# A graph network with two expert layers on one core: an earlier first product, and two pieces of VectorE's work moved to POOL

**Trace summary.** One profiled execution on the slowest core, in us unless ns is written; L12 is line 12 of the kernel. 1 busy time (PEld: TensorE's weight loads), 2 busy tenths in 40 slices (PEclk: granted clock), 3 DMA queues, 4 the chain that ended last, 5 costly groups with the idle time before them and its releaser, 6 DMA issues.

```text
span 2673.5 us, 37572 instructions
## 1 busy us (share of the span) xinstructions
PE 1942.5 (73%) x10213; PEld 1484.5 (56%) x10213; DVE 1544.3 (58%) x4921; ACT 920.2 (34%) x2031; POOL 1399.1 (52%) x1413
## 2 busy tenths in 40 slices
PE   7999766666665699996366666666466666676799
PEld 5888644444443699996244444444344444444477
DVE  5200134343436755556368787788468787888744
ACT  4444499995002244443221111111311111112522
POOL 1100277777770233442477777771477777772233
PEclk9999877777777799998778788888778888788899
DMA  5544577775333799996455555551455555551000
GB/s 210 202 192 189 201 240 243 240 237 191 104 104 106 237 351 351 353 346 226 144 159 174 158 174 166 166 173 33 141 159 173 158 172 160 171 173 38 1 25 25
DMA packets 206434, 472.17 MB, mean 177 GB/s; under 512 B 33181, under 2 KB 99959, under 8 KB 199763
## 3 DMA queue, kind: packets, MB, share of 16 engines
q0 software_dynamic: 63424, 179.09, 23.1%
q1 hardware_dynamic: 111986, 188.65, 19.7%
q10 hardware_dynamic: 30816, 101.99, 10.7%
HBM read 365.49 MB, written 104.92 MB: 176 GB/s over the span
## 4 chain that ended last, share of the span: by engine, by line
PE 35%; POOL 34%; issue 14%; DVE 10%; DMA 4%; ACT 1%; DVEq 1%; POOLq 1%; SPq 0%; ACTq 0%
POOL arena L1474 20%; POOL arena L784 13%; PE banks L422 10%; PE banks L1267 9%; PE banks L1279 3%; DMA arena<-ht,srcT 2%; PE banks L1583 2%; PE banks L1433 1%; PE banks L1584 1%; PE banks L2175 1%; DVE arena L1756 1%; PE banks L2177 1%; PE banks L2176 1%; DVE arena L1672 1%; DVE bns L227 1%
## 5 line engine op out<-in xcount | busy, mean ns | idle before, releaser
L1474 POOL DMA_INDIRECT arena<-ht,srcT x784 | 787.2, 1004 | 312.1 <-issue 233.8
L784 POOL DMA_INDIRECT arena<-tr,idx1T x392 | 374.8, 956 | 327.0 <-DMA tr<-arena 207.9
L812 PE MATMUL banks<-arena 128*128 x884 | 326.9, 527 | 178.8 <-SPq L791 170.9
L1583 PE MATMUL banks<-arena,XT 128*128 128x264 f32 x884 | 376.1, 515 | 102.9 <-DVE arena L1756 84.8
L812 PEld LDWEIGHTS banks<-arena 128*128 128x128 f32 x884 | 214.6, 260 | 290.9 <-issue 256.6
L1584 PE MATMUL banks<-arena,XT 128*128 128x264 f32 x884 | 336.1, 469 | 0.0
L1756 DVE TENSOR_TENSOR arena<-arena,nrmT 128x528 f32<-128x528 f32 x442 | 309.2, 702 | 20.3 <-ACT nrmT L1530 19.0
L1583 PEld LDWEIGHTS banks<-arena,XT 128*128 128x128 f32 x884 | 188.5, 240 | 201.3 <-DVE arena L1756 133.4
L422 PE MATMUL banks<-parts 128*128 128x512 f32 x1200 | 275.0, 391 | 4.7 <-DVE parts L382 4.7
L835 DVE TENSOR_TENSOR X<-X,banks 128x256 f32 x221 | 91.4, 414 | 312.9 <-PE banks L812 312.1
L422 PEld LDWEIGHTS banks<-parts 128*128 128x128 f32 x1200 | 226.1, 189 | 52.2 <-issue 5.3
(11 more groups left out here) (370 smaller groups left out, 3024.9 us busy)
## 6 DMA issues: line engine op xcount, KB each, us to landing
arena<-in_L_ffn_w_dram SPq DMA_DIRECT2D x192, 512.0 KB, 6.1
tr<-arena SPq DMA_DIRECT2D x50, 1024.0 KB, 3.8
XT<-otd ACTq DMA_DIRECT2D x52, 512.0 KB, 4.4
arena<-ohd ACTq DMA_DIRECT2D x52, 512.0 KB, 5.7
arena<-dld ACTq DMA_DIRECT2D x28, 512.0 KB, 4.8
otd<-arena ACTq DMA_DIRECT2D x28, 512.0 KB, 4.5
ohd<-arena ACTq DMA_DIRECT2D x28, 512.0 KB, 3.1
arena<-ht,srcT POOLq DMA_INDIRECT x784
```

The costliest lines, as they stand in the source:

```text
L784: pool.indirect_dma_start(Gr[:, o:o + D], None, TR, bass.IndirectOffsetOnAxis(ap=idx1T[:, q:q + 1], axis=0)).then_inc(d_g[b % NG], 16)
L812: mm = ten.matmul(B[n][:, 0:D], OHr[:, n, h, :], Gr[:, h * D:][:, bass.ds(o, D)], start=(h == 0), stop=(h == 1))
L1474: pool.indirect_dma_start(Gall[:, o:o + ROW], None, HT[L], bass.IndirectOffsetOnAxis(ap=srcT[:, q:q + 1], axis=0)).then_inc(d_g[b % NG], 16)
L1583: ten.matmul(B[n][:, 0:MSG], OH[b][:, 2 * j, :], WG[:, j, 0, :], start=True, stop=False)
```

**Old kernel.**

| what | value |
| --- | --- |
| median of 3 runs | 2677.5 us (2675.18 to 2677.88) |
| profiled execution, its own time | 2675.26 us |
| its span | 2673.5 us |
| busy: PE / DVE / POOL / ACT | 73% / 58% / 52% / 34% |
| first group of x landed (chain of waits: 0.81 + 4.52) | 5.33 us |
| last relation product ends (chain: 124.81 + 185.00) | 309.81 us |
| combine begins on DVE | 1245.51 us |
| division between the attention layers begins on DVE | 1856.92 us |

**Reference program.**

```python
x = x + relational_gnn(layernorm(x))     # 3125 nodes, 50000 edges, 16 relations, 256 features
x = x + moe(layernorm(x))                # 16 experts, the best 2 of each node
x = x + gat(layernorm(x))                # two attention layers, 8 heads of 32, elu between
x = x + shared_and_gated_mlp(layernorm(x))

# relational_gnn
transformed = einsum('ni,rio->rno', h, weight)          # weight: 16 x 256 x 256
out = segment_sum(transformed[rel_type, src] * norm, dst)

# the end of moe, for each node: sum over its two choices of weight * expert output

# gat
h = gat_conv(x, W1, ..., b1)
h = elu(h)
out = gat_conv(h, W2, ..., b2)
```

**Modification.** The first group of x is loaded ahead of the weights, the other groups behind them. Five tiles are turned before the first product, with the weight casts between their copies; each of the other 20 is turned behind one product group, 5 in each of the tiles 1 to 4. The table steps come three tiles later. In the combine POOL multiplies and adds the first choice, and VectorE adds the second. In the second attention layer the first group is split in two and three tiles, and POOL adds the bias.

```diff
+        def turned0(i):
+            return B[6 + i % 2]
...
+        def dve_norm0(g):
+            vec.wait_ge(d_x[g], 32 if g == NGR - 1 else 16)
+            tiles = range(g * GT, g * GT + GT)
...
+            vec.wait_ge(sq_ok, MV[LN0] // GT + g + 1)
...
+        def pe_norm0(i):
+            ten.wait_ge(xn_ok, LN0 + i + 1)
+            if i > 1:
+                ten.wait_ge(xt_ok, LN0 + i - 1)
+            src = xn[:, i % 4, :]
+            ten.transpose(turned0(i)[:, 0:P], src[:, 0:P], ident[:, :])
+            ten.transpose(turned0(i)[:, P:2 * P], src[:, P:2 * P], ident[:, :]).then_inc(tp_ok, 1)
+
+        def tile_behind(i, j):
+            return i * GT + j - 2 if 0 < i < NGR and 2 <= j < 2 + GT else None
...
         def act_weights():
+            act_root0(0)
+            act_norm0(0)
             for g in range(4):
                 q = slice(4 * g, 4 * g + 4)
                 act.wait_ge(d_w[g], 32)
                 act.copy(whi[:, :, q, :], wraw[:, :, q, :]).then_inc(wh_ok, 1)
+                act_norm0(g + 1)
...
                 mm.then_inc(tm_ok, 1)
+                if tile_behind(i, j) is not None:
+                    pe_norm0(tile_behind(i, j))
...
         def act_transform():
             for i in range(NT):
                 act_rows(i)
+                if i + 1 < NGR:
+                    act_root0(i + 1)
 
         def pe_transform():
+            for i in range(GT):
+                pe_norm0(i)
             for i in range(NT):
                 pe_rows(i)
-                pe_tables(i)
+                if i == NGR:
+                    ten.wait_ge(xt_ok, LN0 + NT)
+                pe_tables(i - TABLES)
...
+        def pool_combine():
+            for g in range(NGR):
+                y = YB[g % 2]
+                for i0, i1 in ((0, 2), (2, GT)) if g == 0 else ((0, GT),):
+                    pool.wait_ge(*((d_c2, 32) if i1 == 2 else (d_cb[g % 2], 32 * (g // 2 + 1))))
+                    for n in range(i0, i1):
+                        i = g * GT + n
+                        v = pl.put(pool.tensor_scalar(y[:, 0, n], y[:, 0, n], m8[:, i, 0:1], None, ALU.mult))
+                        pool.wait_ge(pl.sem, v)
+                        pool.tensor_tensor(X[:, i, :], X[:, i, :], y[:, 0, n], ALU.add).then_inc(ru_ok, 1)
...
-                    half.append(dv.put(vec.scalar_tensor_tensor(X[:, i, :], y[:, 0, n], m8[:, i, 0:1], X[:, i, :], ALU.mult, ALU.add)))
...
+                    vec.wait_ge(ru_ok, HALF0 + i + 1)
                     vec.scalar_tensor_tensor(X[:, i, :], y[:, 1, n], m8[:, i, 1:2], X[:, i, :], ALU.mult, ALU.add).then_inc(cb_ok, 1)
...
+        GROUPS = ((0, 2), (2, 5), (5, 10), (10, 15), (15, 20), (20, 25))
...
         def pool_first_layer():
+            pool_combine()
             pl.put(pool.memset(ACC[:, LOW:], 0.0))
...
+            dve_denominators(*GROUPS[0])
+            heads(0)
+            dve_denominators(GROUPS[0][1], NT)
+            heads(1)
             vec.memset(hst, 1.0).then_inc(one_ok, 1)
...
+            heads(2)
+            elu(0)
+            elu(1)
+            for n in range(2, NGP):
+                if n + 1 < NGP:
+                    heads(n + 1)
+                elu(n)
...
             exps(0)
+            exps(1)
             for i in range(NT):
-                if i % GT == 0 and i // GT + 1 < NGR:
-                    exps(i // GT + 1)
+                if i % GT == 0 and i // GT + 2 < NGP:
+                    exps(i // GT + 2)
                 act_turned(ELU, i)
...
+                x = of_group(O, n)
+                pool.tensor_tensor(x, x, bb2[0].rearrange("p (o c) -> p o c", o=1).to_broadcast([P, t1 - t0, D]),
+                                   ALU.add).then_inc(el_in, 1)
+                pool.memset(ACC[:, t0 * MSG:t1 * MSG], 0.0)
...
         @block.sync
         def _(eng):
-            sp_x()
+            sp_x(0, 1)
             sp_weights()
+            sp_x(1, NGR)
+            sp_ahead()
```

More of the change, by code:

```diff
@@ L209, in dve_const, with sp_x @@
             vec.wait_ge(k_ok, CONST)
-        def sp_x():
-            for g in range(NGR):
+        def sp_x(g0, g1):
+            for g in range(g0, g1):
                 t0, t1 = g * GT, min(g * GT + GT, NT - 1)
                 sync.dma_start(X[:, t0:t1, :], a["x"][t0 * P:t1 * P, :].rearrange("(t p) d -> p t d", p=P)).then_inc(d_x[g], 16)
+            if g1 < NGR:
+                return
             sync.wait_ge(k_ok, 1)
@@ L286, in act_norm, with act_root0, act_norm0 @@
                     then(i)
-        def dve_norm0():
-            dve_norm(LN0, lambda g: vec.wait_ge(d_x[g], 32 if g == NGR - 1 else 16))
+        def turned0(i):
[3 more added lines that the diff above has]
+            tiles = range(g * GT, g * GT + GT)
+            st = []
+            for i in tiles:
+                if i >= 10 and i % GT == 0:
+                    vec.wait_ge(mv_ok, MV[LN0] + i - 5)
+                st.append(dv.put(vec.bn_stats(bns[:, i % 10, :], X[:, i, :])))
+            for n, i in enumerate(tiles):
+                vec.wait_ge(dv.sem, st[n])
+                vec.bn_aggr(mv[:, i, :], bns[:, i % 10, :]).then_inc(mv_ok, 1)
+            vec.wait_ge(sq_ok, MV[LN0] // GT + g + 1)
+            rs = rstd[:, g * GT:(g + 1) * GT]
+            vec.wait_ge(dv.sem, dv.put(vec.reciprocal(rs, rs)))
+            for i in tiles:
+                if i > 3:
+                    vec.wait_ge(tp_ok, LN0 + i - 3)
+                vec.tensor_scalar(xn[:, i % 4, :], X[:, i, :], mv[:, i, 0:1], rstd[:, i:i + 1], ALU.subtract,
+                                  ALU.mult).then_inc(xn_ok, 1)
+        def pe_norm0(i):
[7 more added lines that the diff above has]
+            return i * GT + j - 2 if 0 < i < NGR and 2 <= j < 2 + GT else None
+        def act_root0(g):
+            act.wait_ge(mv_ok, MV[LN0] + (g + 1) * GT)
+            act.activation(rstd[:, g * GT:(g + 1) * GT], mv[:, g * GT:(g + 1) * GT, 1], ACT.Sqrt,
+                           bias=epsc[:, 0:1]).then_inc(sq_ok, 1)
+        def act_norm0(i):
+            act.wait_ge(tp_ok, LN0 + i + 1)
+            act.copy(XT[:, :, i * P:(i + 1) * P],
+                     turned0(i)[:, 0:2 * P].rearrange("p (k c) -> p k c", k=2)).then_inc(xt_ok, 1)
         base0 = top[0]
@@ L357, in sp_weights, with sp_ahead @@
                                    a["L0_gnn_weight"][q, k * P:(k + 1) * P, :].rearrange("r p d -> p r d")).then_inc(d_w[g], 16)
+        def sp_ahead():
             sync.dma_start(ahead[0], a["dst"].rearrange("(p j) -> p j", j=RL)).then_inc(d_ch, 16)
@@ L374, in dve_weights @@
         def dve_weights():
[L375 to L378, removed]
+            dve_rows(0)
             for g in (0, 1, 3):
@@ L382, in dve_weights, with dve_ahead @@
                 vec.tensor_tensor(wlo[:, :, q, :], wraw[:, :, q, :], whi[:, :, q, :].bitcast(F32), ALU.subtract).then_inc(wl_ok, 1)
+            dve_rows(1)
+        def dve_ahead():
+            vec.memset(onesw, 1.0).then_inc(k_ok, 1)
+            vec.memset(ones0, 1.0).then_inc(k_ok, 1)
             vec.wait_ge(d_ch, 64)
@@ L409, in pe_rows @@
                 if i == 0:
-                    if j == 5:
-                        ten.wait_ge(xt_ok, LN0 + NT)
                     if j == 4:
@@ L434, in act_rows @@
                 act.copy(stage[:, i % 2, j * 512:(j + 1) * 512], B[j % 6][:, :]).then_inc(ev_ok, 1)
+                if tile_behind(i, j) is not None:
+                    act_norm0(tile_behind(i, j))
         def sp_rows(i):
@@ L470, in unsorted @@
             with eng.If_ne(reg, 0):
-                eng.wait_ge(d_tr[0], 64)
-                eng.wait_ge(d_tr[1], 64)
+                eng.wait_ge(d_tr[0], 32 * 4)
+                eng.wait_ge(d_tr[1], 32 * 3)
                 body()
@@ L537, in dve_sort @@
                 vec.tensor_copy(raw[k], recv[k][:, :, n]).then_inc(s_raw, 1)
+        TABLES = 3
         def pe_tables(i):
@@ L667, in sp_transform @@
                 sp_rows(i)
-                sp_tables(i)
+                sp_tables(i - TABLES)
         def act_transform():
@@ L682, in dve_transform @@
                     dve_rows(i + NX - 1)
-                dve_tables(i)
+                if i + 1 < NGR:
+                    dve_norm0(i + 1)
+                if i == NGR - 1:
+                    dve_ahead()
+                dve_tables(i - TABLES)
         def bank(eng, name):
@@ L765, in pool_gather @@
         def pool_gather():
+            pool.wait_ge(k_id, UPPER)
             pool.wait_ge(tb_ok, 1)
@@ L1342, in dve_moe @@
             dve_down(MT - 1)
+        HALF0 = 2
+        def pool_combine():
[8 more added lines that the diff above has]
+                        pool.tensor_tensor(X[:, i, :], X[:, i, :], y[:, 0, n], ALU.add).then_inc(ru_ok, 1)
         def dve_combine(g):
@@ L1348, in dve_combine @@
                 vec.wait_ge(*((d_c2, 32) if i1 == 2 else (d_cb[g % 2], 32 * (g // 2 + 1))))
-                half = []
                 for n in range(i0, i1):
                     i = g * GT + n
```

(63 more changed lines are left out.)

**Estimate beforehand.** The prediction took TensorE to bound the first stage and POOL, instead of VectorE, to set the combine's pace. Gains of 7 (start), 2 (combine) and 1.5 (second layer) sum to 10.5 us, so 2667 us, 8 in 10 between 2658 and 2675.

**Outcome.** About level: a run takes 0.16% more time than it did.

The changed kernel takes 2682.67 us (median of 34 runs) where the kernel before takes 2678.34 us beside it (34 runs): ratio 1.0016, 95% interval 1.0011 to 1.0021. That is 4.3 us slower, between 2.9 and 5.6 us.

A forecast was written before the change was run, and what follows sets the result against it.

The forecast's parts named there:

- the first product at 17 us: First stage: first relation product estimated at 17 us instead of 30.57, 13.5 us earlier.
- a cost of 6.5 us for the twenty turned tiles: First stage: twenty tiles turned on busy TensorE, forty transposes costing 5 us, taken as 6.5 with changing over.
- a net 7 us: First stage: gain of 7 us left from the 13.5 us earlier start after the turning between products.
- the estimate of 0.6 us for each POOL instruction of 256 columns and 1.3 us a tile: Combine: POOL takes 6.5 us a group and sets the pace, before 7.9 on VectorE; 2 us gain in all.
- The forecast's own way to slower: Combine: POOL needs 1 us for each of 50 instructions, 16 us longer, 2685 us; chance of slower 0.09.
- a gain of 1.5 us: Second attention layer: smaller first groups bring the first turned tile's copy forward, despite ScalarE's third exponential before it; 1.5 us.

**Why the prediction was wrong.**

It forecast 2667 us, 10.5 us faster; the kernel became 4.3 us slower. The main cause is the combine. POOL needs 1.71 us a tile for the first choice, which made a group of five tiles take 9.05 us instead of 7.88, and POOL's clearing behind it blocked VectorE: together the stretch from the last expert row's store to the last store of the projected rows grew from 61.5 to 75.0 us. With the combine alone put back on VectorE the kernel took 0.9974 of the time before, against 1.0016 with it on POOL: 11 us.

The first stage: right in the main. The forecast had the first product at 17 us, with two weight casts between three turned tiles ahead of it, a cost of 6.5 us for the twenty turned tiles, and a net 7 us. The first product came at 16.6 us, the tiles cost 4.8 us, and the stage ended 8.2 us earlier. The two casts did stand between the tiles, but the second of them waited 0.86 us for its weights, a load that the forecast did not count; that 16.6 lies so near 17 is in part luck. With this part of the change alone the kernel took 0.9961 of the time before (0.9946 to 0.9976), 10.4 us less.

The combine: the step that failed is the estimate of 0.6 us for each POOL instruction of 256 columns and 1.3 us a tile. The addition took 0.72 us and the multiplication by a per-row weight 0.93. At 1.3 the group would have taken 6.5 us and VectorE would have gained; at 1.71 it takes 8.5 before any blocking. The estimate came from a subtraction of 512 columns at 1.09 us; the same kernel's subtraction of 128 columns took 0.41, which puts one of 256 columns at an estimated 0.64. So the size was read well, but one operation's price was taken for both, and the multiplication had no row to take it from. In the changed kernel VectorE waited 14.4 us for POOL's additions and POOL never waited for VectorE, and with the multiplication left out the groups came 5.5 to 7.6 us apart and the kernel took 0.9974 of the time before, so the pace was POOL's own. The forecast's own way to slower, POOL at 1 us an instruction and 2685 us, is nearly what happened, with a chance of 0.09 that was far too small. Its mechanism was right; its total came near in part by luck, for the stretch grew by 13.5 us and not 16, and the second layer, counted on for a gain of 1.5 us, lost 5.4.

A second step was missing: that the engines get in each other's way. The first choice cost VectorE 2.1 us a group, but taking it away made the rest longer: five normalisations 2.85 us instead of 1.7. And the clearing, which ran before the combine and cost nothing there, now ran behind it, beside the last normalisations: 3.95 us instead of 1.7. With the clearing moved to VectorE's idle end they took 1.71 us again and the stretch was 69.9 us; the kernel's time, 1.0009 of the time before (0.9995 to 1.0023), can't be told from 1.0016.

The second layer: forecast 1.5 us gain, measured 5.4 us loss. Both are of the stretch from the first division to the last store of the projected rows. The failing step is again the missing blocking: the forecast counted POOL's bias as work beside VectorE's. With the bias back on VectorE, which costs it 1.49 us a group of five tiles, the stretch took 44.9 us, against 50.5 with the bias on POOL and 45.1 before, and the kernel 1.0001 of the time before (0.9989 to 1.0012). VectorE's two operations behind it fell from 2.75 and 1.65 us to 1.49 and 0.82. Three of VectorE's operations, over 4 us long each, stand on the chain of waits with the bias on POOL. The smaller first groups gave nothing that the runs show.

The Trainium skill, "SBUF — State Buffer", section "Who interferes with whom", says that VectorE and POOL share one pair of ports as an exclusive lock: an operation with two inputs in SBUF contends with a POOL instruction that reads, one in a two-port mode with any POOL instruction, and there the one that comes second blocks fully. The traces agree, though they don't show an operation's mode: VectorE's single-input operation of 768 columns took 4.38 us, until POOL's bias and its clearing, which reads nothing, were both done, and the two-input one took 3.99 us beside a bias; before the change a two-input operation took its usual 1.49 us beside a clearing:

```profile
1861.39 1.49 DVE L1826 TENSOR_TENSOR arena<-arena 128x1280 f32<-128x1280 f32 x1
1861.74 1.20 POOL L1867 MEMSET arena<- 128x1320 f32 x1
```

The Trainium skill, "GPSIMD Engine Reference", section 3.1, gives POOL about twice VectorE's time for an addition of 2048 columns. For a subtraction of 2048 columns these traces have somewhat less: 2.29 us on VectorE and 3.81 on POOL in the changed kernel, and 4.51 on POOL in the kernel before, where one of VectorE's ran beside its first 0.8 us. At 256 columns the addition took 0.72 us on POOL where VectorE's whole multiply and add took 0.48.

The parts add up to the whole: 10.4 us won by the start, 11 lost by the combine and 4 by the bias give 4.6 us slower, and 4.3 was measured. Each part is known to some 3 to 4 us either way, so that the sum comes so near is in part luck.

**What to carry to other kernels.**

Work moved from VectorE to POOL is priced by POOL's instruction of that operation and that size: here one fused VectorE instruction of 0.48 us became two of 0.93 and 0.72 us and a pace of 1.71 us, which set the stage. Add what both engines lose while they run side by side, for a POOL instruction that was free ahead of VectorE's work can block it when it moves behind. Where a change has several parts, judge each by its own stretch: the first part here was worth 10 us, and the other two hid it.

**What the runs showed of the hardware.**

A row of short VectorE operations can be held up by several POOL instructions in a row: with POOL only adding, VectorE's five normalisations, 1.7 us alone, took 7.93 us beside the last additions and the clearing of 5.3 us behind them.

The same tail cost different times by TensorE's clock (the granted clock is the share of full speed that TensorE was given). In the changed kernel the stretch behind the last statistics took 23.4 us and in the one with the bias on VectorE, where this part of the code is the same, 20.7; the normalisations took 3.95 us in both. The windows (busy us of each engine, count, then granted clock, DMA share, GB/s) of the changed kernel and then of the other:

```profile
1282.50:1304.20 21.70, 16.16 (x68) 12.54 (x68) 8.54 (x25) 9.42 (x49) 3.00 (x1) 0.84 0.25 87
```

```profile
1282.00:1301.10 19.10, 14.72 (x75) 11.40 (x73) 8.62 (x25) 10.48 (x54) 3.04 (x1) 1.00 0.32 110
```

The granted clock was 0.84 on average in the first, with the stretch from 1284.4 to 1291.1 us at 0.50, which is 1.2 of 2.4 GHz, and 1.00 in the second. In the first TensorE turned no tile between 1280.84 and 1285.70 us, in the second between 1282.04 and 1285.24. Where the normalisations are not held up, the same stretch took 20.15 us in the kernel before, at a mean granted clock of 0.92, and 18.47 both with the combine put back and with the clearing moved, at 1.00. So the clock cost the changed kernel 2.7 us here and the kernel before 1.7, and some 1 us of the 13.5 between them is clock. At a mean clock of 0.99 and 1.00 the clearing cost 2.25 us (20.72 less 18.47), as much as the normalisations lost to it.
